# Scores of two attention layers: eight small products per group become one of 512 columns

### What is the reference?

```python
# layer 0
a1 = jnp.matmul(x, a[:D]); a2 = jnp.matmul(x, a[D:])
e = jax.nn.leaky_relu(a1 + jnp.swapaxes(a2, 1, 2), negative_slope=0.2)
att = jax.nn.softmax(jnp.where(adj > 0, e, MASK_VAL), axis=1)
hid = jax.nn.elu(jnp.matmul(att, h))
# layer 2
e = f_i[:, :, None] + f_j[:, None, :]
e = jnp.where(e > 0, e, ALPHA * e)
attention = jax.nn.softmax(jnp.where(adj == 0, NEG_INF, e), axis=2)
# layer 1: attention with scores of five relations; layer 3: three GRU steps
```

### Which lines change?

The row and column terms no longer have a product each. The pieces lie in two blocks of 32 rows. In the lower block the turned pieces stay ones (set at the start) on the one side, and on the other a VectorE operation multiplies them, out of PSUM, with the 0/1 matrix that chooses the graph, repeated over four graphs (`spread`). In the upper block ScalarE's copy gives the turned pieces on the one side, and the 0/1 matrix, set at the start, stands on the other. One product of 512 columns then adds both terms for all four graphs. The new VectorE calls are put into the existing order; TensorE's order of calls is as before.

```diff
             def split(s, u, before, whole):
-                piece = [pieces[u][:, 0:2 * NR].rearrange("p (t b q) -> p t b q", t=2, b=GB)[:, :, :, n]
-                         for n in range(NP)]
+                rows = pieces[u][:, 0:2 * HALF_ROWS].rearrange("p (t c) -> p t c", t=2)[:, :, 0:NR]
+                piece = [rows.rearrange("p t (b q) -> p t b q", b=GB)[:, :, :, n] for n in range(NP)]
...
             def relation_transposed(g):
-                nc.scalar.activation(hT["L1"][:, :], ps["L1"][:, :], ACT.Copy)\
-                    .then_inc(hT_done["L1"], 1)
+                nc.scalar.activation(hT["L1"][:, :], ps["L1"][:, :], ACT.Copy)
...
             def copy_pieces(s, g):
-                nc.scalar.activation(piecesT[u][:, :], ps[u][:, W - D:W], ACT.Copy)\
+                nc.scalar.activation(piecesT[u][HALF_ROWS:2 * HALF_ROWS, :],
+                                     ps[u][HALF_ROWS:2 * HALF_ROWS, W - D:W], ACT.Copy)\
                     .then_inc(piecesT_done[s], 1)
...
+            def spread_pieces(s, g):
+                dve.wait_ge(pieces_in_psum[s], g + 1)
+                u = of(s, g)
+                nc.vector.tensor_tensor(by_graph(spread[u][0:HALF_ROWS, :]),
+                                        ps[u][0:HALF_ROWS, W - D:W].unsqueeze(1)
+                                        .to_broadcast([HALF_ROWS, GB, D]),
+                                        by_graph(chosen[0:HALF_ROWS, :]), ALU.mult)\
+                    .then_inc(spread_done[s], 1)
+
+            def clear_pieces():
+                for u in PIECED:
+                    nc.vector.memset(spread[u][:, :], 0.0)
+                    last = nc.vector.memset(piecesT[u][:, :], 0.0)
+                after_prep(last)
+                for u in PIECED:
+                    last = nc.vector.memset(piecesT[u][0:HALF_ROWS, :], 1.0)
+                after_prep(last)
...
+            clear_pieces()
             prepare_chosen()
...
             reset_times_hidden(2, 4)
+            spread_pieces("L0", 9)
             add_input_part(2, 4)
...
             reset_times_hidden(1, 4)
+            spread_pieces("L2", 5)
             add_input_part(1, 4)
...
-            def piece_scores(u, b, stop):
-                nc.tensor.matmul(part(ps[u], b), part(chosen[0], b), piecesT[u][:, :],
-                                 start=False, stop=False)
-                return nc.tensor.matmul(part(ps[u], b), piecesT[u][:, :], part(chosen[1], b),
-                                        start=False, stop=stop)
+            def piece_scores(u, start, stop):
+                return nc.tensor.matmul(ps[u][:, :], piecesT[u][:, :], spread[u][:, :],
+                                        start=start, stop=stop)
             def scores_0(g):
                 pe.wait_ge(piecesT_done["L0"], g + 1)
+                pe.wait_ge(spread_done["L0"], g + 1)
...
+                piece_scores(u, True, False)
                 for b in range(GB):
-                    nc.tensor.matmul(part(ps[u], b), part(mask[u], b), ident_b[:, :],
-                                     start=True, stop=False)
-                    last = piece_scores(u, b, True)
+                    last = nc.tensor.matmul(part(ps[u], b), part(mask[u], b), ident_b[:, :],
+                                            start=False, stop=(b == GB - 1))
...
             def scores_2(g):
+                pe.wait_ge(spread_done["L2"], g + 1)
                 pe.wait_ge(piecesT_done["L2"], g + 1)
...
-                for b in range(GB):
-                    last = piece_scores("L2", b, b == GB - 1)
-                last.then_inc(scores_done["L2"], 1)
+                piece_scores("L2", False, True).then_inc(scores_done["L2"], 1)
```

### Where does the old version spend its time?

The page is one execution under the profiler, slowest core; times in us unless marked ns, Lnnn a source line. Parts: engine busy times, 40 slices in busy tenths (PEclk is TensorE's granted clock), DMA queues, the critical chain, the costliest instruction groups (busy, mean ns, idle before and its releaser), DMA issues.

```text
span 510.0 us, 10677 instructions
## 1 busy us (share of the span) xinstructions
PE 485.9 (95%) x3365; PEld 421.4 (83%) x3384; DVE 416.8 (82%) x1291; ACT 424.5 (83%) x1022; POOL 362.4 (71%) x446
## 2 busy tenths in 40 slices
PE   7968898999999999999999999999999999999997
PEld 7957786888788989889888988898988887777786
DVE  4877589888989989898989898988979978777643
ACT  2877879997999899998989899989999798778641
POOL 6846586778887969797878788796977655464520
PEclk9988999999999999999999999999999999999999
DMA  6990000000000000000000000000000000000001
GB/s 178 265 291 12 2 1 3 0 2 1 2 22 1 24 1 22 1 23 1 22 2 3 21 1 22 2 22 1 23 1 23 1 22 1 21 2 21 22 1 41
DMA packets 20638, 14.40 MB, mean 28 GB/s; under 512 B 2657, under 2 KB 17761, under 8 KB 20577
## 3 DMA queue, kind: packets, MB, share of 16 engines
q1 hardware_dynamic: 19728, 13.41, 9.6%
q10 hardware_dynamic: 848, 0.23, 0.2%
HBM read 9.44 MB, written 4.19 MB: 27 GB/s over the span
## 4 chain that ended last, share of the span: by engine, by line
PE 74%; ACT 9%; POOL 8%; DVE 5%; issue 4%; DVEq 0%; POOLq 0%; ACTq 0%
PE ps_side L2616 7%; PE ps_row L2477 5%; PE ps_z L2622 4%; PE ps_z L2623 4%; PE ps_z L2624 4%; PE ps_side L2477 3%; PE ps_side L2622 3%; PE ps_row L2502 3%; PE ps_side L2623 3%; PE ps_side L2624 3%; PE ps_row L2591 3%; PE ps_L L2584 3%; PE ps_L L2483 3%; PE ps_L L2539 3%; PE ps_row L2601 3%
## 5 line engine op out<-in xcount | busy, mean ns | idle before, releaser
L425 POOL TENSOR_TENSOR diff<-hTf,gate_r 128x512 f32<-128x512 f32 x48 | 67.3, 1402 | 22.7 <-ACT gate_r L892 21.2
L792 ACT ACTIVATE prob_L<-prob_L,negm_L 128x128 f32<-128x128 f32 x188 | 73.2, 401 | 2.0 <-DVE negm_L L1674 1.9
L409 POOL TENSOR_TENSOR rstd_L<-veps_L,minus_half 128x4 f32<-128x4 f32 x63 | 69.4, 1101 | 5.2
L1629 DVE SCALAR_TENSOR_TENSOR xn_L<-x_sb,stats_L,rstd_L 128x128 f32<-128x128 f32 x192 | 55.3, 352 | 17.6 <-PE ps_L L2584 11.1
L430 POOL TENSOR_TENSOR hT_lo<-hTf,hT_hi 128x512 fp32r<-128x512 f32 x32 | 41.3, 1291 | 31.8 <-ACT hT_hi L898 31.7
L2616 PE MATMUL ps_side<-adj_sb,hN 128*128 128x128 f32 x384 | 51.4, 277 | 0.8 <-ACT hN L904 0.8
L2616 PEld LDWEIGHTS ps_side<-adj_sb,hN 128*128 128x128 f32 x384 | 47.9, 191 | 2.4 <-ACT hN L904 1.0
L1617 DVE BATCH_NORM_STATS2 stats_L<-x_sb 128x6 f32<-128x256 f32 x126 | 46.3, 421 | 1.7 <-DMA x_sb<-in_x_dram 1.1
L454 POOL TENSOR_SCALAR mask_L<-adj_sb 128x512 bf16<-128x512 int32 x31 | 47.4, 1529 | 0.0
L436 POOL TENSOR_TENSOR hT_lo<-hTf,hT_hi 128x512 fp32r<-128x512 f32 x16 | 20.7, 1295 | 35.4 <-ACT hT_hi L859 35.4
L1731 DVE SCALAR_TENSOR_TENSOR gate_r<-gate_r,hidden_n 128x512 f32<-128x512 f32 x48 | 33.0, 688 | 11.4 <-ACT gate_r L881 11.2
(11 more groups left out here) (234 smaller groups left out, 1611.1 us busy)
## 6 DMA issues: line engine op xcount, KB each, us to landing
out_dram<-x_sb SPq DMA_DIRECT2D x16, 256.0 KB, 2.3
x_sb<-in_x_dram SPq DMA_DIRECT2D x1, 768.0 KB, 7.6
adj_sb<-in_adj_dram SPq DMA_DIRECT2D x1, 768.0 KB, 6.2
x_sb<-in_x_dram SPq DMA_DIRECT2D x2, 256.0 KB, 4.3
adj_sb<-in_adj_dram SPq DMA_DIRECT2D x2, 256.0 KB, 4.7
w_ih_sb<-in_L_gnn_w_ih_dram SPq DMA_DIRECT2D x1, 192.0 KB, 4.5
w_hh_sb<-in_L_gnn_w_hh_dram SPq DMA_DIRECT2D x1, 192.0 KB, 4.4
w_l_sb<-in_L_gnn_weight_dram SPq DMA_DIRECT2D x1, 192.0 KB, 3.7
```

Source lines behind the costliest of these rows:

```text
L409: nc.gpsimd.tensor_tensor(rstd[u][:, :], veps[u][:, :], minus_half[:, :], ALU.pow).then_inc(rstd_done[s], 1)
L425: nc.gpsimd.tensor_tensor(diff[k][:, :], hTf[k][:, :], gate_r[k][:, :], ALU.subtract).then_inc(diff_done[k], 1)
L792: last = nc.scalar.activation(part(prob[u], b), part(prob[u], b), ACT.Exp, bias=negm[u][:, b:b + 1], scale=-1.0, accum_out=psum_row[u][:, ...
L1629: last = nc.vector.scalar_tensor_tensor(part(xn[s], b), graph(x_sb, g, b), stats[s][:, b, 1:2], rstd[s][:, b:b + 1].to_broadcast([P, D]), ...
```

### How fast was the old version?

| | |
|---|---|
| time, median of 3 runs | 511.95 us (511.31 to 512.03) |
| the profiled execution's span | 510.0 us |
| its mean granted TensorE clock | 0.993 |
| TensorE products, busy | 485.9 us (95%) |
| TensorE weight loads, busy | 421.4 us (83%) |
| ScalarE, busy | 424.5 us (83%) |
| VectorE, busy | 416.8 us (82%) |
| GpSimd, busy | 362.4 us (71%) |

### What was predicted before the run?

The prediction took TensorE to bound the steady stretch. It added 1.5 us over 15 groups and about 1 us at the start to the kernel before, and gave 514.0 us, between 508.5 and 519.5, with slower at 0.53.

### What happened to the run time?

Change in run time: +0.85%.

The changed kernel takes 516.68 us (median of 8 runs, 515.93 to 518.34), the kernel before 512.18 us in the same session. The ratio is 1.0085, with a 95% interval of 1.0058 to 1.0112: slower by 4.5 us, clear of the noise. The forecast was 514.0 us.

The account below looks back on a forecast made before the run.

Parts of the forecast that it names:

- What bounds the steady stretch: Between 250 and 300 us TensorE is the limit, busy 49.71 of 50 us; VectorE has about 2.9 us slack a group.
- The prices: Per layer and group, eight products (0.44 us) become one of about 0.23 us; each added VectorE operation takes about 0.69 us.
- Layer 0's half of the gain: Layer 0's saved 0.21 us a group only lengthens TensorE's 0.34 us wait for GpSimd's pieces of layer 2.
- Layer 2's half: Layer 2's saved 0.21 us a group is lost: its spread ends near 273.85, stalling the mask product 0.2 us.
- the late scaled values: Behind layer 2's spread, scaled values come about 1.0 us later, costing layer 0's mix another 0.1 to 0.2 us.
- the steady term: Steady groups each lose 0.1 us, +1.5 us over 15 groups.
- About 1 us at the start: At the start, chains lack work beside them and a 0.69 us operation replaces a 0.29 us copy: about 1 us lost.
- The way to the other side: VectorE's idle time absorbs both operations; TensorE keeps layer 2's 0.21 us and half of layer 0's: about 507.5 us; faster 0.29.

### Why was the prediction right about the direction and too small in size?

The forecast was 514.0 us, between 508.5 and 519.5, with slower as the likeliest outcome; measured were 516.68 us, 4.5 us over the kernel before, where 2.05 us had been forecast. (The forecast's own terms, 1.5 us in the steady groups and 1 us at the start, add up to 2.5 us, so to 514.5.) The direction was in part luck: the steady groups, which were most of the sum, came out faster, and the loss came from the start and the end. The main cause is VectorE's 32 added operations of 0.67 us, the spreads, for which TensorE waits in the start and at the end: without them (the scores then lack one of their two terms) the kernel took 509.7 us, with them cut to four columns 510.2 us. Most of the loss arises in one stretch: with the six groups' scores between 53 and 107 us put back to eight small products, the kernel took 513.2 us.

**What bounds the steady stretch.** The forecast had TensorE at the limit and VectorE with 2.9 us of slack a group. That held: TensorE is still busy 49.5 of 50 us, and a group takes no longer with 1.3 us of new VectorE work in it.

**The prices.** The forecast had eight products 55 ns apart replaced by one of 512 columns at about 0.23 us, and 0.69 us for the spread. Measured: 0.22 us and 0.67 us. The spread works on 32 of 128 partitions and writes bf16, and yet takes what the full operations beside it take (0.69 us). The Trainium skill, "VectorE: DVE Perf Modes", section "The perf-mode tier table", has an operation on two tensors at its slowest rate when an operand lies in PSUM; the trace agrees, with 0.67 us for a bf16 result read from PSUM.

**Layer 0's half of the gain goes into the wait for GpSimd's pieces.** Shown in direction: with the spreads left out, that wait grew from 2.8 us over 8 groups (0.35 each) to 4.9 over 9 (0.54). In size it was a little off: 0.32 of the 0.44 us a group counted, not 0.21. With the spreads in place the same wait is 0.74 us a group. The 0.20 us more are about what the spreads cost a steady group (27.45 us for 27.27).

**Layer 2's half is lost in a stall of 0.2 us, the late scaled values cost 0.1 to 0.2 us more, so a steady group loses 0.1 us.** This step failed, and with it the sign of the steady term. A steady group takes 27.45 us, for 27.59 before: 1.1 us won over eight groups, where the sum had 1.5 us lost over 15. The forecast let VectorE carry a lag of 0.35 us up to the operation (reset times hidden) ahead of layer 2's spread. Against TensorE there is none in the trace: that operation starts 0.02 us behind the load of the pieces (248.74 and 248.72), as before (272.15 and 272.12, 0.03 us), and had even waited 0.15 us for ScalarE; TensorE was by then itself later, by the longer wait for the pieces. Part of the added time went into gaps that no wait names: this operation and the addition behind it, which reads its result, started 0.73 us apart in the kernel before (272.15 and 272.88):

```profile
272.88 0.69 DVE L1738 TENSOR_TENSOR gate_r<-gate_r,ps_row 128x512 f32<-128x512 f32 x1
```

With the spread between them they start 1.21 us apart (248.74 and 249.95), so an operation of 0.67 us cost 0.48 us of VectorE's time. The spread ended at 250.02 us, 0.22 us before the mask's weights load at 250.24, so it did not hold them up: the 0.28 us of idle time there were there before.

**About 1 us at the start.** This step had the right sign and a quarter of the size: 3.8 us between 53 and 107 us. The forecast charged the 0.4 us by which the spread is longer than ScalarE's copy, and nothing for VectorE's own queue. Three things were missing. First, from 74.5 to 87 us VectorE was busy 12.25 of 12.5 us in the kernel before, and TensorE already waited 1.8 us for it; there each spread counts in full, 1.2 us for two. The kernel before shows this in VectorE's own timeline of that stretch; the forecast went by averages over 50 us. Second, where the spread of layer 0's group 4 stands behind six weight preparations, TensorE waited 1.5 us for it; with the operation cut to four columns it still waited 1.15 us. Third, the clock: behind TensorE's longer wait of 2.63 us it was granted 0.50 for about 3 us, and the way from there to the next pieces took 12.28 us, against 10.98 us in the kernel before, 11.01 with the start's spreads cut to four columns, and 10.91 with throw-away products in the wait, all three at a granted clock of 1.00. What the clock cost is shown by that; that the wait brought it down is not, since with the four-column spreads TensorE was busy only 0.04 of 2 us at the same place and kept the full clock. The Trainium skill, "TensorE: Matmul & The Clock Gate", section "What's actually happening", has the clock at two levels only, 1.2 and 2.4 GHz; the trace agrees, with 0.50 in the windows of 1 us behind the wait and 1.00 ahead of it.

**The end** was not in the sum. It costs 1.2 us: TensorE waits 1.6 us in three waits for the spreads of layer 2's last groups. By then layer 0 has run out; that this leaves too little other work to hide them is argued, not tested. With these three groups' scores put back to eight small products too, the stretch took 127.5 us, for 128.8 with them changed and 127.6 before. The waits of the changed kernel from 400 to 475 us:

```profile
PE ps_row L2620 <- DVE spread_L L1777: 1.6, 3, 0.7
```

**The way to the other side.** The forecast gave 507.5 us, if VectorE's idle time takes up both operations everywhere. Only in the steady stretch were the groups faster, by 0.14 us each where that way asks for about 0.3; even with no spread at all the kernel needed 509.7 us.

**What stays open.** The first 53 us came out 0.5 us longer. VectorE has some 2.4 us more of clears and casts at their start, but they put off its first norm by 0.05 us only (4.34 to 4.39 us). In two kernels with the same clears and first groups this point lay at 53.9 and 54.5 us, and in two with a few more clears and casts, alike up to there, at 52.6 and 54.2 us, with a mean granted clock of 1.00 and 0.93 over the first 52 us. So 0.5 us can't be put down to the change. Of the 3.8 us of the start, 0.7 us lie ahead of group 4's pieces, where the changed kernel was granted 0.50 around 55 to 58 us; no run separates the clock from the wait there. Fewer throw-away products, that end with the wait, and a better place for the spread of group 4 were not tried. With the spreads left out 0.12 us a group of the saved products did not count, while the wait for GpSimd's pieces grew by 0.19 us; what gave the difference back was not found.

### What carries over to other kernels?

A steady average is no price for work that is also done in the ramp: before adding an operation to a second engine, look at that engine's own timeline in the start and at the end, where the first engine already waits for it, for there each added operation counts in full. Where the first engine waits longer than before, look at its granted clock just behind the wait, and compare executions of equal mean clock too. And a change that costs in the ramp and gains in the steady part can be split by group: the new form only where the second engine has idle time ahead of the reader.

### What did the runs show of the hardware?

- VectorE's operation on 32 partitions and 512 columns, float32 from PSUM to bf16, took 0.67 us, as much as one on 128 partitions; on 4 columns it took 0.12 to 0.15 us. In a full queue operations of 0.67 to 0.69 us started 0.60 us apart.
- A throw-away float32 product of 128 columns is two passes of 0.11 us in the trace: 18 calls came out as 36 rows, and the next product started 4.0 us after the first.
- A wait of 2.63 us was followed by the lower clock, one of 2.59 us in a nearly identical kernel was not. By the length of one wait alone the clock could not be told here.
- The mean granted clock differs between executions of one kernel, and the time with it: the kernel before spanned 507.7 to 508.5 us at 1.000 and 512.4 to 513.0 us at 0.990.
